# A decoder layer on eight cores: the attention sink as a 101st key of the transposed scores, and the row maximum in two bf16 terms

## The chip, the cores and the metric

The kernel runs on the 8 cores of one Trainium2 chip, every core with the same program and its own 4 of the 32 sequences; the cores exchange nothing. The metric is the device time of the slowest core, in microseconds.

## What is computed

One decoder layer: self-attention with rotary embedding and a sink, cross-attention to a short context, and a feed-forward part with fp8-like rounding. The change is in the softmax of the self-attention. T is 100 tokens, there are 32 heads of width 64 over 8 key-value heads:

```python
logits = einsum('bqhmd,bkhd->bhmqk', q, k) * SM_SCALE        # causal mask: -inf above the diagonal
m = max(logits, axis=-1)
e = exp(logits - m)
exp_sink = exp(s - m)                                        # s: one learned number for each head
w = e / (sum(e, axis=-1) + exp_sink)
out = einsum('bhmqk,bkhd->bqhmd', w, v)
```

The sink takes part in the denominator alone. The cross-attention has the same form without it.

## The kernel before

Each core handles its 4 sequences in two groups of 2 (`G = 2`, index `g`), and each sequence is a row block `b` of 100 tokens. All the work is cut into units such as `('M', 'a', b, j)`, and one hand-written table, `ORDER`, sets their sequence. Every engine walks the whole table and issues, in that sequence, only its own part of each unit. So each engine's queue, and that of the transfers that SyncE issues, is in the order of the table, and an instruction that waits holds up all behind it on its engine. PSUM is cut into three wide and two narrow slots that the units take in rotation, in the order of the table; a unit's slot is claimed by TensorE and freed by the engine that reads it last.

The self-attention of one row block (`kind` is "a") runs so:

- `M`, four units of 8 heads: scores with queries in rows, only to find the maximum. TensorE puts the causal mask into PSUM by a product with an identity (L543), adds Q K (L547), and VectorE reduces (L1225) into `mx`.
- `mT`, one unit: TensorE transposes the maxima to 32 heads x 100 queries (L687). VectorE writes minus the maximum as a sum of three bf16 terms into `MR`: the first from PSUM (L1233), the rest from PSUM (L1235), the second term (L1238, after it has freed the slot) and the third (L1240), both from SBUF. SyncE then copies the three rows of each head to rows 100 to 102 of `maskT_m` (L479), each transfer 32 pieces of 200 bytes into one row. VectorE computes sink minus scaled maximum (L1244, `sink_shift`), and ScalarE its exponential (L878, `sink_exp`).
- `S`, four units: scores with keys in rows. One product of `idb`, which has an identity of 100 rows and three rows of ones, with `maskT_m` (L563) puts in the mask and minus the maximum; L566 and L567 add K Q. ScalarE takes the exponential of the 100 x 800 block into `probs` (L872).
- `V`, four units: TensorE multiplies `probs` with V (L590). V carries a column of ones behind each head, so that the 65th output of each head is the sum of the exponentials. VectorE adds the exponential of the sink (L1255, `den`), takes the reciprocal (L1258) and multiplies (L1263).
- `OT`, `Y`: transposition (L601) and output projection (L519), with the residual added by VectorE (L1273).

The cross-attention (`kind` is "c", 16 heads) has the same units; its `mT` has the four VectorE operations and three transfers but no sink, and its `V` takes the reciprocal from PSUM (L1260).

Between these units lie others that the prediction touches: `qk` (projection of four heads, rotation on VectorE at L1209 and L1210 and on GpSimd at L1000 and L1001), `split` (halves of the rotated values, written to DRAM by SyncE at L452), `qload` (SyncE loads Q of 8 heads back, four transfers each, L471), `later` (masks, `idb` and the sinks are loaded, L438), `wsplit` (a weight piece split into two fp16 halves, L773 on ScalarE and L1119 on VectorE), and the rounding of the feed-forward weights (`mask rows`, `scale rows`, `round rows`, `turn rows`: L957, L970 and L975 on GpSimd). At the start VectorE waits for the constants (L1041), and GpSimd zeroes and fills the spare columns of V (L928 to L934).

## Time and profile before

| | us |
|---|---|
| median of 3 timed runs (lowest, highest) | 258.49 (258.11, 259.14) |
| span of the profiled execution, slowest core (core 2) | 255.3 |
| spans of all eight cores | 252.8 to 255.3 |
| busy on the slowest core: TensorE products | 188.6 (74%) |
| VectorE | 205.6 (81%) |
| ScalarE | 103.9 (41%) |
| GpSimd | 122.4 (48%) |
| chain that ended last, by engine (page of core 5) | VectorE 44%, TensorE 33%, GpSimd 11%, unexplained issue 10% |

The profiled execution's own time is not recorded apart from its span; the span runs from the first to the last instruction of one core, and the timed runs stand 3.2 us above it. Times inside the profile are counted from the start of the span. PE is TensorE, DVE VectorE, ACT ScalarE, POOL GpSimd, SPq the queue of transfers that SyncE issues. The granted clock is TensorE's, 1.00 for its full 2.4 GHz.

### The profile page before, as it was taken

To read this page: it belongs to the slowest core of one execution; us is meant where nothing else is said; L and a number is where in the kernel's file an instruction comes from. 1 tells how busy PE (TensorE), PEld (TensorE's weight loads), DVE (VectorE), ACT (ScalarE), POOL (GpSimd) and SP (SyncE) were. 2 spreads that over 40 slices of the span, in tenths; PEclk is the share of its full clock that TensorE was granted. 3 is DMA by queue.
4 is the path that set the end of the run, shared out by engine and by line. 5 is a ranking of instruction groups with operands and counts; after the bars stand their busy time and mean duration, and the time that the engine had idled before them with its cause. 6 is when DMAs were issued, how large, how long until landed. Compare 5 with 4: busy or idle time off the path is not lost.

```text
span 254.6 us, 4746 instructions; the slowest of 8 cores (252.8 to 255.3 us)
## 1 busy us (share of the span) xinstructions
PE 188.5 (74%) x1692; PEld 161.5 (63%) x1692; DVE 205.9 (81%) x437; ACT 104.5 (41%) x236; POOL 121.3 (48%) x125
## 2 busy tenths in 40 slices
PE   0049557576686999969999999999998797580703
PEld 0038353554475788969977889899988686460501
DVE  0499699999997999898889889656898686969581
ACT  3044373453184278652243744433531333332211
POOL 3234788668859867869541175134104226203000
PEclk9999965799998699995999999999999799866575
DMA  4996547884632028286410110200000000000001
GB/s 113 248 309 194 179 149 181 174 191 124 170 90 64 32 77 228 82 172 143 131 34 6 21 42 4 58 3 13 20 3 3 3 0 21 0 0 16 0 0 32
DMA packets 24416, 21.20 MB, mean 83 GB/s; under 512 B 16370, under 2 KB 20314, under 8 KB 24394
## 3 DMA queue, kind: packets, MB, share of 16 engines
q1 hardware_dynamic: 23850, 19.47, 29.0%
q0 software_dynamic: 544, 1.44, 2.2%
q8 instruction: 13, 0.21, 0.4%
q14 instruction: 9, 0.07, 0.1%
HBM read 15.88 MB, written 4.51 MB: 80 GB/s over the span
## 4 chain that ended last, share of the span: by engine, by line
DVE 44%; PE 33%; POOL 11%; issue 10%; ACT 2%; DVEq 0%; ACTq 0%; POOLq 0%
PE slot L519 7%; PE slot L590 7%; DVE rope L1209 5%; DVE rope L1210 4%; POOL rope_sums L1000 3%; DVE row_max_a L1225 3%; PE slot L743 2%; DVE split L365 2%; DVE wqk_lo L1119 2%; PE slot L571 2%; PE slot L543 2%; DVE ffn_rows L1079 2%; PE slot L563 2%; PE slot L601 2%; DVE ffn_rows L1133 1%
## 5 line engine op out<-in xcount | busy, mean ns | idle before, releaser
L519 PE MATMUL slot<-xT_hi,wqk_hi 128*128 128x200 f16 x80 | 23.5, 294 | 13.9 <-ACT rope L851 5.5
L590 PE MATMUL slot<-V,probs 100*100 100x68 f32 x256 | 27.8, 269 | 1.8 <-ACT probs L872 1.8
L590 PEld LDWEIGHTS slot<-V,probs 100*100 100x100 f32 x256 | 26.9, 184 | 2.7 <-issue 2.2
L1000 POOL TENSOR_TENSOR rope_sums<-rope 128x200 f32<-128x200 f32 x20 | 18.5, 923 | 16.8 <-DVE rope L1210 16.3
L970 POOL TENSOR_TENSOR ffn_rows<-ffn_rows 128x512 f32<-128x512 f32 (+2 forms) x8 | 11.6, 1450 | 27.1 <-DVE ffn_rows L1079 27.1
L519 PE MATMUL slot<-xT_lo,wqk_hi 128*128 128x200 f16 x80 | 23.5, 294 | 0.0
L519 PE MATMUL slot<-xT_hi,wqk_lo 128*128 128x200 f16 x80 | 23.4, 293 | 0.0
L1209 DVE TENSOR_TENSOR rope<-rope,cosT 128x400 f32<-128x400 f32 x20 | 16.7, 833 | 4.0 <-ACT rope L851 4.0
L519 PEld LDWEIGHTS slot<-xT_hi,wqk_hi 128*128 128x128 f16 x80 | 9.3, 117 | 16.1 <-ACT rope L851 6.1
L987 POOL TENSOR_TENSOR rstd<-var_eps,half 100x1 f32<-100x1 f32 (+1 forms) x10 | 7.4, 744 | 24.3 <-DVE var_eps L1158 24.3
L543 PE MATMUL slot<-maskM,idb 100*100 100x400 bf16 x48 | 16.9, 352 | 2.2 <-issue 2.2
L519 PE MATMUL slot<-wo_hi,attn_outT_hi 128*100 128x256 f16 x64 | 17.5, 273 | 0.0
L851 ACT ACTIVATE rope<-slot,bqk 128x200 f32<-128x200 f32 x40 | 14.8, 422 | 6.5 <-PE slot L519 6.5
L519 PE MATMUL slot<-wo_lo,attn_outT_hi 128*100 128x256 f16 x64 | 17.4, 272 | 0.0
L519 PE MATMUL slot<-wo_hi,attn_outT_lo 128*100 128x256 f16 x64 | 17.4, 272 | 0.0
L859 ACT ACTIVATE split<-rope_sums 128x400 f16<-128x400 f32 x20 | 10.6, 534 | 14.5 <-POOL rope_sums L1001 13.4
L1225 DVE TENSOR_REDUCE row_max_a<-slot 100x8 f32<-100x800 f32 x16 | 15.3, 981 | 0.6 <-PE slot L547 0.6
L872 ACT ACTIVATE probs<-slot 100x800 f32<-100x800 f32 x16 | 13.3, 841 | 5.0 <-PE slot L567 4.8
L1210 DVE TENSOR_TENSOR rope<-rope,sinT 128x400 f32<-128x400 f32 x20 | 15.0, 752 | 0.0
L661 PE MATMUL slot<-id,XN 100*128 100x100 f32 x16 | 2.9, 288 | 16.0 <-DVE XN L1166 16.0
L590 PE MATMUL slot<-XV,xprobs 100*100 100x68 f32 x128 | 12.8, 254 | 2.6 <-issue 2.6
L1001 POOL TENSOR_TENSOR rope_sums<-rope 128x200 f32<-128x200 f32 x20 | 14.7, 733 | 0.0
(205 smaller groups left out, 609.4 us busy)
## 6 DMA issues: line engine op xcount, KB each, us to landing
rotated_qk<-split SPq DMA_DIRECT2D x20, 200.0 KB, 2.4
QA<-rotated_qk SPq DMA_DIRECT2D x32, 100.0 KB, 3.0
XK<-in_woT SPq DMA_DIRECT2D x8, 256.0 KB, 3.7
QA<-in_wqkT SPq DMA_DIRECT2D x6, 256.0 KB, 7.5
maskT_m<-in_maskT SPq DMA_DIRECT2D x2, 625.0 KB
XK<-in_wqkT SPq DMA_DIRECT2D x4, 256.0 KB, 7.9
KA<-rotated_qk SPq DMA_DIRECT2D x8, 100.0 KB, 2.8
ffn_rows<-in_w_down SPq DMA_DIRECT2D x2, 352.0 KB, 3.3
```

Source lines behind the costliest of these rows:

```text
L519: ins = pe.matmul(out, a(x), b(y), start=(first and i == 0), stop=(last and i == len(pairs) - 1))
L543: pe.matmul(tile(at, *t)[0:T, k, 0:4 * T], idb[0:T, :], maskM[:], start=True, stop=False)
L590: ins = pe.matmul(tile(at, *t)[0:T, n // 4, (n % 4) * W:(n % 4) * W + W], PR[kind][:, p, n * T:(n + 1) * T], v, start=True, stop=True)
L851: ins = act.activation(ab[:, n % 2, h, :], tile(at, *unit)[:, 0, h * N:(h + 1) * N], ACT.Identity, bias=bqk[:, 2 * u + h:2 * u + h + 1])
L859: act.activation(R[n % 2][:, 0:2, :], rsum[:, n % 2, :, :], ACT.Copy).then_inc(rope_hi, 1)
L872: act.activation(PR[kind][:, j % 2 if kind == "a" else 0, :].rearrange("p (k n) -> p k n", k=2), tile(at, *unit)[0:T, :, 0:4 * T], ACT.Exp ...
L970: pool.tensor_tensor(w, w, wf[2][0:rows, 0:m * cols], ALU.subtract).then_inc(row_sub, 1)
L1000: pool.tensor_tensor(rsum[:, k, 0, :], abcos[:, k, 0, :], ab[:, k, 1, :], ALU.subtract)
L1001: pool.tensor_tensor(rsum[:, k, 1, :], abcos[:, k, 1, :], ab[:, k, 0, :], ALU.add).then_inc(rope_sum, 1)
L1209: dve.tensor_tensor(abcos[:, k], ab[:, k], cosT[:].unsqueeze(1).broadcast_to([P, 2, N]), ALU.mult)
L1210: dve.tensor_tensor(ab[:, k], ab[:, k], sinT[:].unsqueeze(1).broadcast_to([P, 2, N]), ALU.mult).then_inc(rope_rot, 1)
L1225: dve.tensor_reduce(mx[kind][b][:, 8 * j:8 * j + 8], ps[0:T, :, 0:4 * T].rearrange("p k (h n) -> p k h n", n=T), AX.X, ALU.max).then_inc(f ...
```

## The change

The sink becomes a 101st key. `idb` gets 105 rows and 101 columns: rows 100 and 101 are ones over all columns (minus the maximum, now in two terms), and rows 102 to 104 are zero over the 100 real keys and one in the last column. Behind these rows `maskT_m` holds the sink of each head, divided by the score scale and split into three bf16 terms. The first product of `S` thus writes 101 rows to PSUM, the last of which is sink minus maximum. The exponential runs over 101 partitions, and V gets a 101st row that is zero but for the ones of the sum columns. So the sum column of `V` comes out with the sink in it, and the separate shift, exponential and addition go.

A new unit `sinkT` prepares the sink rows once: TensorE transposes `sink_bc`, VectorE makes three terms in four operations, and SyncE copies them, three rows into each of the two `maskT_m` buffers. The second term of the maximum is written straight from PSUM, and the third is dropped, for both attentions.

```diff
-ZEROED = 3 + 1 + 3 * G
+MT = 2
+SK = 3
+KROWS = T + MT + SK
+ZEROED = 3 + 1 + 3 * G + 1
...
-    (0, ('M', 'a', 0, 0)), (0, ('qload', 2)), (1, ('qk', 0)), (1, ('qk', 1)), (0, ('ctxT',)), (0, ('qload', 3)),
+    (0, ('M', 'a', 0, 0)), (0, ('sinkT',)), (0, ('qload', 2)), (1, ('qk', 0)), (1, ('qk', 1)), (0, ('ctxT',)), (0, ('qload', 3)),
...
-        later = [(maskM[:], io["maskM"]), (idb[:], io["idb"]), (sink_bc[:], io["sinks"])]
+        later = [(maskM[:], io["maskM"]), (idb[0:T, 0:T], io["idb"][0:T]), (sink_bc[:], io["sinks"])]
+        later += [(idb[T:T + MT, 0:T // 2], io["idb"][T:T + MT, 0:T // 2]),
+                  (idb[T:T + MT, T // 2:T + 1], io["idb"][T:T + MT, 0:T // 2 + 1])]
+        later += [(idb[T + MT + k:T + MT + k + 1, 1:T + 1], io["idb"][T - 1:T]) for k in range(SK)]
@@ SyncE @@
+                elif what == "sinkT":
+                    sp.wait_ge(sink_rdy, 1)
+                    for m in MB["a"]:
+                        for k in range(SK):
+                            sp.dma_start(m[T + MT + k:T + MT + k + 1, :], SR[:, k, :]).then_inc(sink_ld, 16)
                 elif what == "later":
+                    sp.wait_ge(zeroed, ZEROED)
...
-                    wait_at(sp, mr_rdy[kind], g, G, b + 1)
+                    wait(sp, drained(at, *unit))
-                    for k in range(3):
+                    for k in range(MT):
@@ TensorE @@
-                    pe.matmul(out, idb[:], MB[kind][b][:, h0 * T:(h0 + 4) * T], start=True, stop=False)
+                    pe.matmul(tile(at, *t)[0:keys, k, 0:4 * T], idb[0:rows, 0:keys], MB[kind][b][:, h0 * T:(h0 + 4) * T],
+                              start=True, stop=False)
...
+                elif what == "sinkT":
+                    wait(pe, claim(at, *unit))
+                    pe.wait_ge(later_ld, 16 * len(later))
+                    pe.transpose(tile(at, *unit)[0:NH, 0, 0:T], sink_bc[:], id32[0:T, 0:T]).then_inc(full_sem(at, *unit), 1)
@@ ScalarE @@
-                elif what == "mT" and unit[1] == "a":
-                    wait_at(act, sm_rdy, g, G, b + 1)
-                    act.activation(es[b][:], sm[b][:], ACT.Exp).then_inc(es_rdy, 1)
@@ GpSimd @@
+                    pool.memset(idb[:], 0.0).then_inc(zeroed, 1)
+                    pool.wait_ge(fills, 2)
@@ VectorE @@
+            for v in V:
+                fill(dve.memset(v[96:T + 1, :, 0:NKV * VS], 0.0))
...
-                    dve.scalar_tensor_tensor(out=rest, in0=ps[0:nh, 0, 0:T], scalar=-1.0, in1=m[0:nh, 0, :],
-                                             op0=ALU.mult, op1=ALU.subtract).then_inc(free_sem(at, *unit), 1)
+                    dve.scalar_tensor_tensor(out=m[0:nh, 1, :], in0=ps[0:nh, 0, 0:T], scalar=-1.0, in1=m[0:nh, 0, :],
+                                             op0=ALU.mult, op1=ALU.subtract).then_inc(free_sem(at, *unit), 1)
+                elif what == "sinkT":
+                    step(dve.tensor_scalar(SR[:, 0, :], ps[0:NH, 0, 0:T], up, None, ALU.mult))
+                    dve.scalar_tensor_tensor(out=sink_rest[:], in0=ps[0:NH, 0, 0:T], scalar=up, in1=SR[:, 0, :],
+                                             op0=ALU.mult, op1=ALU.subtract).then_inc(free_sem(at, *unit), 1)
                     wait(dve, drained(at, *unit))
-                    step(dve.tensor_copy(m[0:nh, 1, :], rest))
+                    step(dve.tensor_copy(SR[:, 1, :], sink_rest[:]))
                     settled(g)
-                    dve.tensor_tensor(m[0:nh, 2, :], rest, m[0:nh, 1, :], ALU.subtract).then_inc(mr_rdy[kind], 1)
-                    if kind == "a":
-                        dve.scalar_tensor_tensor(out=sm[b][:], in0=mx["a"][b][:], scalar=-scale, in1=sink_bc[:],
-                                                 op0=ALU.mult, op1=ALU.add).then_inc(sm_rdy, 1)
+                    dve.tensor_tensor(SR[:, 2, :], sink_rest[:], SR[:, 1, :], ALU.subtract).then_inc(sink_rdy, 1)
...
-                    if kind == "a":
-                        wait_at(dve, es_rdy, g, G, b + 1)
-                        step(dve.tensor_tensor(den[:, j % 2].rearrange("p (k h) -> p k h", k=2), v[:, :, :, hd],
-                                                   es[b][:, 8 * j:8 * j + 8].rearrange("p (k h) -> p k h", k=2), ALU.add))
-                        settled(g)
-                        step(dve.reciprocal(rden[kind][:, j % 2], den[:, j % 2]))
-                    else:
-                        step(dve.reciprocal(r, v[:, :, :, hd]))
+                    step(dve.reciprocal(r, v[:, :, :, hd]))
```

How this moves instructions, at three places. First SyncE, from the last splits of group 0 (`rotated_qk<-split`) over the loads of Q for heads 16 to 31 (`QA<-rotated_qk`) to the rows of the first maximum (`maskT_m<-neg_max_a`). Before:

```order
L452 DMA rotated_qk<-split 128x800 x2
L471 DMA QA<-rotated_qk 32x8x200 x8
L452 DMA rotated_qk<-split 128x800
L428 DMA XK<-in_woT 128x512
L452 DMA rotated_qk<-split 128x800
L479 DMA maskT_m<-neg_max_a 1x32x100 x3
L452 DMA rotated_qk<-split 128x800
```

and with the change:

```order
L465 DMA rotated_qk<-split 128x800 x2
L445 DMA maskT_m<-sink_rows 1x32x100 x6
L484 DMA QA<-rotated_qk 32x8x200 x8
L465 DMA rotated_qk<-split 128x800
L432 DMA XK<-in_woT 128x512
L465 DMA rotated_qk<-split 128x800
L492 DMA maskT_m<-neg_max_a 1x32x100 x2
L465 DMA rotated_qk<-split 128x800
```

Six transfers of the sink rows, with a wait for VectorE ahead of them, now stand in front of the eight Q loads, and the rows of a maximum are two transfers and no longer three.

Second VectorE, from the maximum unit of row block 1 in group 0 to the first `V` unit and the weight piece behind it (`wo_lo`). Before:

```order
L1233 TENSOR_SCALAR neg_max_a<-slot 32x100
L1235 SCALAR_TENSOR_TENSOR mr_rest_a<-slot,neg_max_a 32x100
L1238 CAST neg_max_a<-mr_rest_a 32x100
L1240 TENSOR_TENSOR neg_max_a<-mr_rest_a,neg_max_a 32x100
L1244 SCALAR_TENSOR_TENSOR sink_shift<-row_max_a,sink_bc 100x32
L1255 TENSOR_TENSOR den<-slot,sink_exp 100x8
L1258 RECIPROCAL rden_a<-den 100x8
L1263 TENSOR_TENSOR attn_out<-slot,rden_a 100x512
L1119 SCALAR_TENSOR_TENSOR wo_lo<-XK,wo_hi 128x512
```

and with the change:

```order
L1254 TENSOR_SCALAR neg_max_a<-slot 32x100
L1256 SCALAR_TENSOR_TENSOR neg_max_a<-slot,neg_max_a 32x100
L1277 RECIPROCAL rden_a<-slot 100x8
L1280 TENSOR_TENSOR attn_out<-slot,rden_a 100x512
L1140 SCALAR_TENSOR_TENSOR wo_lo<-XK,wo_hi 128x512
```

The two operations on SBUF alone, the sink shift and the denominator are gone, and the `V` unit follows the second term directly.

Third VectorE behind the first reduction of group 0 (`row_max_a`), where the new unit stands ahead of the rotations of group 1 (`rope`), with the change:

```order
L1246 TENSOR_REDUCE row_max_a<-slot 100x8
L1262 TENSOR_SCALAR sink_rows<-slot 32x100
L1264 SCALAR_TENSOR_TENSOR sink_rest<-slot,sink_rows 32x100
L1267 CAST sink_rows<-sink_rest 32x100
L1269 TENSOR_TENSOR sink_rows<-sink_rest,sink_rows 32x100
L1230 TENSOR_TENSOR rope<-rope,cosT 128x400
L1231 TENSOR_TENSOR rope<-rope,sinT 128x400
```

Before, the rotation followed the reduction directly. TensorE's transposition for this unit takes a narrow PSUM slot, so that from there on every narrow unit of the table has the other of the two slots.

## Rows read from the trace of the kernel before

**Rows 1.** Windows: us, busy PE, PEld, DVE, ACT, POOL (instructions), granted clock, DMA share, GB/s
```profile
60.00:75.00 15.00, 10.75 (x113) 8.72 (x113) 14.77 (x26) 7.93 (x23) 11.52 (x14) 1.00 0.47 120
75.00:90.00 15.00, 11.50 (x71) 9.43 (x71) 13.35 (x23) 5.42 (x13) 13.42 (x13) 0.77 0.21 65
115.00:135.00 20.00, 19.05 (x172) 17.22 (x173) 17.32 (x39) 5.89 (x16) 13.25 (x13) 0.83 0.46 101
187.00:255.00 68.00, 42.16 (x360) 35.03 (x358) 49.80 (x117) 18.68 (x36) 14.48 (x13) 0.78 0.03 7
```

**Rows 2.** VectorE by line: busy us, mean ns, idle; last row: L1235, min/median/max ns
```profile
L1258 DVE RECIPROCAL rden_a<-den 100x8 f32<-100x8 f32 x16 | 3.2, 203 | 0.5
...
L1240 DVE TENSOR_TENSOR neg_max_a<-mr_rest_a,neg_max_a 32x100 bf16<-32x100 f32 x4 | 3.1, 779 | 0.1
...
L1255 DVE TENSOR_TENSOR den<-slot,sink_exp 100x8 f32<-100x8 f32 x16 | 2.6, 160 | 1.4 <-PE slot L590 0.8 <-issue 0.3
...
L1240 DVE TENSOR_TENSOR neg_max_c<-mr_rest_c,neg_max_c 16x100 bf16<-16x100 f32 x4 | 2.5, 632 | 0.1
...
L1238 DVE CAST neg_max_a<-mr_rest_a 32x100 bf16<-32x100 f32 x4 | 2.1, 536 | 0.1
...
L1238 DVE CAST neg_max_c<-mr_rest_c 16x100 bf16<-16x100 f32 x4 | 1.9, 485 | 0.1
...
L1244 DVE SCALAR_TENSOR_TENSOR sink_shift<-row_max_a,sink_bc 100x32 f32<-100x32 f32 x4 | 1.8, 440 | 0.0
...
L1260 DVE RECIPROCAL rden_c<-slot 100x8 f32<-100x8 f32 x8 | 1.6, 201 | 0.7 <-PE slot L590 0.7
...
L1235 DVE SCALAR_TENSOR_TENSOR mr_rest_a<-slot,neg_max_a x4: 249/250/250, 70.5 to 149.9; 32x100 f32<-32x100 f32 x4
```

**Rows 3.** Timeline of VectorE at the first row maximum: start us, us, engine, line
```profile
57.87 0.98 DVE L1225 TENSOR_REDUCE row_max_a<-slot 100x8 f32<-100x800 f32 x1
```

**Rows 4.** Chain that ended last, in order of time, at 191 us: start us, us, what
```profile
191.08 0.21 DVE neg_max_c L1238
```

**Rows 5.** SyncE: timeline, then row transfers and Q loads, min/median/max ns, us to landing
```profile
59.00 5.16 SPq L471 DMA_DIRECT2D QA<-rotated_qk  x8
...
L479 SPq DMA_DIRECT2D maskT_m<-neg_max_a x12: 509/584/623, 71.8 to 152.0; - x12
...
L471 SPq DMA_DIRECT2D QA<-rotated_qk x32: 303/444/2124, 45.0 to 127.1; - x32
...
DMA to landing us min/median/max: 3.0/3.6/5.6
```

**Rows 6.** Timelines of TensorE and VectorE at the last maximum unit of block 0
```profile
67.02 0.34 PE L543 MATMUL slot<-maskM,idb 100*100 100x400 bf16 x1 [0.89 <-issue]
...
67.36 1.87 DVE L1225 TENSOR_REDUCE row_max_a<-slot 100x8 f32<-100x800 f32 x2
```

**Rows 7.** Timelines at the two maximum units of group 0, VectorE and GpSimd
```profile
70.77 0.68 DVE L1238 CAST neg_max_a<-mr_rest_a 32x100 bf16<-32x100 f32 x1
...
84.05 1.27 POOL L970 TENSOR_TENSOR ffn_rows<-ffn_rows 128x512 f32<-128x512 f32 x1 [0.36 <-DVE ffn_rows L1079]
84.46 0.92 DVE L1238 CAST neg_max_a<-mr_rest_a 32x100 bf16<-32x100 f32 x1
85.40 1.27 POOL L975 TENSOR_TENSOR qT_tT<-ffn_rows,ffn 128x512 f16<-128x512 f32 x1
86.70 1.24 DVE L1244 SCALAR_TENSOR_TENSOR sink_shift<-row_max_a,sink_bc 100x32 f32<-100x32 f32 x1
```

**Rows 8.** Chain that ended last, at 134 us
```profile
134.59 1.26 DVE neg_max_a L1240
```

**Rows 9.** Timeline of VectorE at the start of the program
```profile
8.84 0.23 DVE L1041 CAST id<-id 128x128 f16<-128x128 f32 x1 [7.33 <-DMA bo_bc<-in_bo]
```

**Rows 10.** TensorE's wait ahead of 115 us, and the window of 116 us
```profile
115.34 0.79 PE L601 MATMUL slot<-id,attn_out 100*128 100x100 f32 x4 [2.35 <-DVE X L1273]
...
116.00:117.00 1.00, 1.00 (x8) 1.00 (x8) 1.00 (x3) 0.83 (x2) 1.00 (x1) 0.50 1.01 199
```

More of the change, by code:

```diff
@@ L126 @@
 )
-NARROW_TILES = ("xT", "qk", "v", "mT", "OT", "Y", "ctxT", "xq", "xk", "xv", "qT", "tT", "D", "turn rows")
+NARROW_TILES = ("xT", "qk", "v", "mT", "OT", "Y", "ctxT", "xq", "xk", "xv", "qT", "tT", "D", "turn rows",
+                "sinkT")
 WIDE_TILES = ("M", "S", "V", "G", "U", "count")
@@ L558, in scores @@
                 if j == 0:
-                    wait_at(pe, mb_ld[kind][b], g, 48, 48)
+                    wait_at(pe, mb_ld[kind][b], g, 16 * MT, 16 * MT)
+                    if kind == "a" and g == 0 and b == 0:
+                        pe.wait_ge(sink_ld, 2 * SK * 16)
+                rows, keys = (KROWS, T + 1) if kind == "a" else (T + MT, T)
                 for k in range(2):
@@ L1216, in part @@
                     wait(dve, filled(at, *unit))
-                    dve.scalar_tensor_tensor(out=V[i][:, unit[1], 0:NKV * VS].rearrange("p (h w) -> p h w", w=VS)[:, :, 0:HD],
+                    dve.scalar_tensor_tensor(out=V[i][0:T, unit[1], 0:NKV * VS].rearrange("p (h w) -> p h w", w=VS)[:, :, 0:HD],
                                              in0=ps[0:T, 0, :].rearrange("p (h d) -> p h d", d=HD), scalar=1.0 / WS,
@@ L1229, in part @@
                     _, kind, b, _ = unit
-                    nh, scale = KINDS[kind]
-                    m, rest = MR[kind][b], mr_rest[kind][0:nh, :]
+                    nh = KINDS[kind][0]
+                    m = MR[kind][b]
                     wait(dve, filled(at, *unit))
```

38 lines of the change are left out of this document (19 added, 19 removed).

## The prediction

> **What bounds the kernel now.** I read the windows by stage first, then the chain of work that ended last, then the timelines of the queues. Four stretches matter [rows 1]. From 60 to 75 us VectorE is busy 14.77 of 15 us and TensorE 10.75: VectorE sets the pace there. From 75 to 90 us TensorE runs at a mean granted clock of 0.77, partly at half speed. From 115 us it takes over (19.05 of 20), and up to 187 us it hardly waits. From 187 us to the end VectorE is busy 49.80 of 68 us and the chain alternates between it and short pieces of TensorE. So a microsecond taken from VectorE counts before 115 us and after 187 us, and counts only where TensorE waits in between. The span of the slowest core is 255.3 us and the median of the timed runs 258.49; I take the 3.2 us between them as unchanged and make the sum against 258.5. All rows are of that core.
>
> **What VectorE loses.** Six groups go [rows 2]: the third-term operations L1238 and L1240 of all eight row-maximum units (2.1 + 1.9 and 3.1 + 2.5 us), the sink shift L1244 (1.8) and the denominator addition L1255 (16 of them, 2.6). That is 14.0 us busy, but not 14.0 us of work. L1235, which reads PSUM, always takes 250 ns; L1238, which reads SBUF alone, has a mean of 536 and 485 ns. The difference is a stall beside GpSimd, and a stall can move to the next operation. I price each place by what stands behind it.
>
> **Step 1, the sink unit on VectorE (+1.1 us).** It stands behind the row maximum that ends at 58.85 us [rows 3]. Its first two operations are of the form of L1235 (0.25 us), the last two of the form of L1238 and L1240; where nothing disturbs it L1238 shows 0.21 us on the chain [rows 4], and I take 0.25 for both; with gaps of 0.03 us that is 1.1 us, so the rows are ready at about 59.95. Nothing hides it. The second quad of group 1 now needs the PSUM slot that this unit holds until VectorE reaches it, about 59.4 us; this delays TensorE, which idles near there anyhow, and adds at most 0.4 us to VectorE, which I leave to the range.
>
> **Step 2, the sink rows on SyncE's queue (in all +2.7 us at the last row maximum of row block 0).** This is the costly part. SyncE works in order, and the unit puts a wait for VectorE and six transfers ahead of the eight that load Q for heads 16 to 31. Before, these eight went out from 59.00 to 64.16 us [rows 5]. Now SyncE waits until 59.95 and issues six row transfers at 0.58 us (the median of the same kind, 584 ns), until 63.5. The eight Q loads then take 8 x 0.444 (their median) = 3.6 us, until 67.1, or 5.16 as before, until 68.7. The last Q load is thus issued 2.9 to 4.5 us late; a Q load lands 3.0 to 5.6 us after its issue. TensorE had been waiting for the old one: its fourth maximum unit starts at 67.02 after 0.89 us idle, 2.9 us after the last issue [rows 6]. Now it starts at about 70.0, and VectorE's reduction, which ran from 68.26 to 69.23 as the second of the pair at 67.36, starts at 70.9: +2.7 us, Step 1 included. Bounds are +1.1 (the loads are hidden) and +4.3. The row transfers of the maxima themselves fall from 24 to 16, but TensorE waited for them hardly at all, so I count nothing.
>
> **Step 3, the first two maximum units (-1.0 and -2.2 us).** In block 0 VectorE leaves out L1238, L1240 and L1244, 70.77 to 71.76 us: -1.0, leaving +1.7. In block 1 the same three took 84.46 to 87.9, -3.4 us, the first of them 0.92 and the last 1.24 us long, beside GpSimd working without a break [rows 7]. What follows them now is a V unit: a reciprocal and a product that read PSUM, 0.9 us, then the split of a weight piece, which reads two SBUF tensors. The last can inherit the rest of a GpSimd operation. L970 ends at 85.32 and L975 at 86.67, so I give back 1.2 us: -2.2 net, leaving -0.5. Bounds are -3.4 (nothing comes back) and -0.7 (only their own time counts). ScalarE had stood still there for the sink shift; that wait goes too, but TensorE, at half clock in that stretch, would not be ready earlier with the next scores.
> By the Trainium skill, SBUF — State Buffer, section "SBUF: two separate sides", a VectorE operation with two SBUF inputs or in a two-port mode and a GpSimd operation exclude each other for a whole instruction, and the loser blocks. This agrees with L1235 staying at 250 ns in the middle of L970. By that rule alone the V unit passes freely and the weight split inherits the stall; were it to win the lock instead, nothing would come back and the sum would be lower by 1.2 us.
>
> **Step 4, the V units (-0.7 us before 115 us, -0.2 after 187).** Each of the sixteen loses L1255 and the gap behind it, 0.18 us. The reciprocal now reads PSUM instead of SBUF; the same operation does this for the cross attention already, 201 ns against 203 [rows 2], so it costs nothing. Eight of them, 1.4 us, lie before 115 us; TensorE is nearly full from 90 us on, so I count half: -0.7, leaving -1.2 at 115 us. One is on the chain after 186 us: -0.2.
> By the Trainium skill, VectorE: DVE Perf Modes, section "The TRN2 errata", an operation from PSUM carries 120 fixed cycles and one from SBUF 58. By this rule each reciprocal would grow by 65 ns and the step would come out 1.0 us smaller in busy time. The trace does not bear it out for this form.
>
> **Step 5, from 115 us to the end (-0.9 and -0.4).** At 134 us the three operations took 1.6 us, 1.26 of them in L1240 [rows 8]; TensorE is the busier engine there and idled only briefly on both sides, so I count a little over half: -0.9, between 0 and -1.6. The cross-attention units later in this stretch are covered by TensorE: nothing, and -0.5 as the lower bound. At 191 us L1238 is on the chain with 0.21 us [rows 4], and behind it 0.14 to 0.25 of L1240: -0.4.
>
> **What costs nothing.** The two memsets of the extra V row (5 x 1040 numbers) and GpSimd's wait for them lie in the 7.33 us in which VectorE waits for constants until 8.84 us [rows 9]. The five small transfers of the identity go out with the mask loads, in a stretch in which SyncE runs ahead of its splits, and the wait ahead of them is long fulfilled. The mask product, the exponential and the V product get one more row or partition, not one more column, so their durations stay.
>
> **The sum.** +2.7 - 1.0 - 2.2 - 0.7 - 0.9 - 0.2 - 0.4 = -2.7 us, 258.5 - 2.7 = **255.8 us**. The bounds of Steps 2 and 3 move this by -2.8 and +3.1.
>
> **Rivals.**
> *A, slower: the late Q loads cool TensorE.* Without the Q loads TensorE idles from about 65.5 to 68 us and again until 70. After it idled 2.35 us until 115.34 us, the granted clock fell from 1.00 to 0.50, the lower of its two levels (1.2 GHz) [rows 10]; the mean of 0.83 from 115 to 135 us is 3.4 us of full clock lost, and the 0.77 from 75 to 90 us is 3.4 as well, so I price one such stretch at 3.2 us. If this comes on top and delays the first scores, the sum has +3.2, and Step 3's larger half is hidden under the slower TensorE (+2.2): 258.5 - 2.7 + 5.4 = 261.2 us. It decides as soon as the granted clock shows 0.50 between 68 and 76 us. Against it: the old low stretch after 80 us may then simply have moved forward.
> *B, no difference: the stalls move.* Only own durations are saved. Step 3 gives 0.7 + 0.7 instead of 3.2 (+1.8), Step 5 gives 0.3 instead of 0.9 (+0.6): 255.8 + 2.4 = 258.2 us. For it: GpSimd's own work does not shrink at all.
> *C, faster still: the wait at 115 us closes.* TensorE waits 2.35 us there for VectorE's residual sum and then runs at half clock. With VectorE 1.2 us earlier and TensorE later by what Step 2 pushed on, the wait falls to 1 us or below. TensorE idled 0.89 us ahead of 67.02 us [rows 6] and the mean clock from 60 to 75 us stayed 1.00. Then 3.2 us come back: 252.6 us.
> *D, the change does less than it says,* with savings only in stretches where TensorE is full: it has the time of B and is counted there.
>
> **Numbers.** Forecast 0.42, A 0.20, B 0.21, C 0.17. The range goes from C with a little of its own spread to just short of A: 252.0 to 260.5. About 0.5% (1.3 us) is what a measurement of this kernel can tell from no change. Faster by over 0.5%: C and nearly all of the forecast, 0.56. Within 0.5%: B and the forecast's upper end, 0.24. Slower by over 0.5%: A, 0.20.
>
> **What would show it.** In the new profile SyncE's six sink transfers should stand at 60 to 63.5 us and the last Q load at 67 or later; TensorE's fourth maximum unit should start near 70 us behind an idle of over 1 us; VectorE's first V unit should come about 1.7 us earlier than at 87.9, and the residual sum that TensorE waits for until 115.34 about 1.2 us earlier. Reciprocals of 200 ns show Step 4 right. I am wrong if the Q loads go out before 63 us, if the V unit starts later than 88 us, or if the granted clock shows another number of stretches at 0.50 than before.

## The result: 2% slower, and the profile after

The changed kernel takes 1.0204 times as long as the kernel before (95% interval 1.0174 to 1.0235). Its profiled execution took 264.5 us, with a span of 262.5 us on the slowest core (core 4); two more runs gave 263.2 and 263.4 us. In some runs, three of the changed kernel's six, one die shows a lower granted clock and takes several per cent longer, and all times, ratios and profiles from here on are of runs without that. The forecast was 255.8 us with a range up to 260.5: it missed, and on the wrong side. Of 258.5 us the loss is 5.3 us.

The windows of core 4, columns as in rows 1:

```profile
60.00:75.00 15.00, 10.02 (x82) 8.30 (x82) 11.30 (x19) 3.63 (x11) 11.36 (x15) 0.83 0.47 115
75.00:90.00 15.00, 11.47 (x89) 9.41 (x89) 10.53 (x17) 8.44 (x23) 5.78 (x7) 0.72 0.23 72
...
115.00:135.00 20.00, 17.82 (x165) 16.68 (x163) 16.50 (x31) 7.82 (x20) 14.04 (x13) 0.83 0.63 141
187.00:262.00 75.00, 49.02 (x422) 41.22 (x421) 54.56 (x124) 21.31 (x41) 15.25 (x14) 0.77 0.03 7
```

VectorE, the pace setter of the stretch from 60 to 75 us [rows 1], is busy 11.30 of 15 us there instead of 14.77, and TensorE's granted clock has fallen from 1.00 to 0.83. VectorE, TensorE and ScalarE are all less busy than before, and the work is late: a queue or a wait is to be looked for. SyncE's timeline shows it:

```profile
59.59 1.89 SPq L465 DMA_DIRECT2D rotated_qk<-split  x2
63.01 4.57 SPq L445 DMA_DIRECT2D maskT_m<-sink_rows  x6
67.78 3.88 SPq L484 DMA_DIRECT2D QA<-rotated_qk  x8
```

The eight Q loads end at 71.66 us; before, they ended at 64.16 [rows 5]. VectorE and TensorE of the same core (VectorE first) show who waits for them:

```profile
60.98 0.98 DVE L1246 TENSOR_REDUCE row_max_a<-slot 100x8 f32<-100x800 f32 x1
61.88 0.24 DVE L1262 TENSOR_SCALAR sink_rows<-slot 32x100 bf16<-32x100 f32 x1
62.15 0.25 DVE L1264 SCALAR_TENSOR_TENSOR sink_rest<-slot,sink_rows 32x100 f32<-32x100 f32 x1
62.44 0.20 DVE L1267 CAST sink_rows<-sink_rest 32x100 bf16<-32x100 f32 x1
62.67 0.25 DVE L1269 TENSOR_TENSOR sink_rows<-sink_rest,sink_rows 32x100 bf16<-32x100 f32 x1
...
73.30 0.99 DVE L1246 TENSOR_REDUCE row_max_a<-slot 100x8 f32<-100x800 f32 x1 [1.35 <-PE slot L560]
77.40 0.99 DVE L1246 TENSOR_REDUCE row_max_a<-slot 100x8 f32<-100x800 f32 x1 [3.11 <-PE slot L560]
```

```profile
72.38 0.34 PE L556 MATMUL slot<-maskM,idb 100*100 100x400 bf16 x1 [2.12 <-issue]
...
75.80 0.54 PE L556 MATMUL slot<-maskM,idb 100*100 100x400 bf16 x1 [1.21 <-issue]
```

TensorE's third maximum unit of block 0 starts at 72.38 us behind 2.12 us idle and its fourth at 75.80; the same mask product takes 0.34 us in the first and 0.54 in the second, with the granted clock at 0.50 from 73.2 us. But the first row of VectorE's fence matters as much: the first row maximum, which the forecast took as untouched, starts at 60.98 us instead of 57.87 [rows 3]. Over the eight cores its median went from 57.4 to 59.2 us. **About a third of the loss was there before the sink unit began.**

That part is found by going backwards through VectorE's rotations (`rope`, the product with `cosT`), of which the sixth starts at 36.0 us in both kernels and the seventh at 40.7 before and 42.6 after (medians of the cores). Between them stands GpSimd, with a gather (a transfer by row numbers, `DMA_INDIRECT`, that GpSimd issues itself) and the sums that the next rotation needs. The kernel before, core 2:

```profile
34.42 1.21 POOL L920 DMA_INDIRECT ffn_rows<-in_w_up,idx_d  x1 [0.30 <-issue]
35.65 1.18 POOL L987 TENSOR_TENSOR rstd<-var_eps,half 100x2 f32<-100x2 f32 x1
36.37 1.04 POOL L1000 TENSOR_TENSOR rope_sums<-rope 128x200 f32<-128x200 f32 x1
```

The changed kernel, core 4, GpSimd and then VectorE:

```profile
34.79 5.05 POOL L937 DMA_INDIRECT ffn_rows<-in_w_up,idx_d  x1 [0.30 <-issue]
39.86 0.74 POOL L1006 TENSOR_TENSOR rstd<-var_eps,half 100x2 f32<-100x2 f32 x1
```

```profile
34.07 0.18 DVE L1176 BATCH_NORM_AGGREGATE mv<-stats 100x2 f32<-100x6 f32 x1
34.52 0.18 DVE L1176 BATCH_NORM_AGGREGATE mv<-stats 100x2 f32<-100x6 f32 x1 [0.27 <-issue]
34.73 0.17 DVE L1179 TENSOR_SCALAR var_eps<-mv 100x2 f32<-100x2 f32 x1
34.81 0.57 DVE L366 TENSOR_TENSOR split<-rope_sums,split 128x400 f16<-128x400 f32 x1
...
38.32 0.68 DVE L1140 SCALAR_TENSOR_TENSOR wv_lo<-XK,wv_hi 128x512 f16<-128x512 f32 x1
42.34 0.96 DVE L366 TENSOR_TENSOR split<-rope_sums,split 128x400 f16<-128x400 f32 x1 [3.33 <-ACT split L880]
```

The gather that GpSimd issued in 1.21 us takes 5.05 and ends 0.84 us behind VectorE's row of eight operations from 34.81 to 39.00 us, which follow each other without a pause and all read two SBUF tensors. GpSimd's sums then come late, ScalarE's half of the split waits for them, and VectorE stands still for 3.33 us (the last row). On the even cores the gather is held like that, on the odd ones the operation behind it (0.96 and 3.91 us). On all eight cores of the kernel before the gather takes 1.20 to 1.25 us. This is not in the diff: nothing near it was changed. What stands ahead of it was: VectorE has two instructions more in its first microseconds, and the 0.27 us gap between its two aggregations is new.

### The profile page after: what moved, and what is told of

Its sections match the earlier page's. It is cut to its first block, busy times and chain, and to the rows that moved or that the text cites. A ratio compares the mean times of both kernels' runs of the same rounds, so it can differ in the third digit from the quotient of the medians.

```text
span 262.5 us, 4704 instructions; the slowest of 8 cores (254.3 to 262.5 us)
## 1 busy us (share of the span) xinstructions
PE 190.6 (73%) x1693; PEld 164.1 (63%) x1693; DVE 195.9 (75%) x407; ACT 104.0 (40%) x232; POOL 123.8 (47%) x126
## 4 chain that ended last, share of the span: by engine, by line
PE 48%; DVE 33%; issue 11%; POOL 5%; ACT 2%; DVEq 0%; ACTq 0%; POOLq 0%
PE slot L532 11%; PE slot L607 10%; PE slot L556 4%; DVE rope L1231 3%; DVE rope L1230 3%; PE slot L560 3%; PE slot L588 2%; PE slot L618 2%; PE slot L579 2%; PE slot L764 2%; DVE split L366 2%; PE slot L665 2%; PE slot L583 2%; DVE wo_lo L1140 2%; PE slot L584 2%
## 5 line engine op out<-in xcount | busy, mean ns | idle before, releaser
L532 PE MATMUL slot<-xT_hi,wqk_hi 128*128 128x200 f16 x80 | 24.3, 304 | 15.4 <-ACT rope L872 5.4
L607 PE MATMUL slot<-V,probs 101*100 101x68 f32 x256 | 25.0, 252 | 0.0
L607 PEld LDWEIGHTS slot<-V,probs 101*100 101x100 f32 x256 | 24.3, 169 | 0.5 <-issue 0.2
L1019 POOL TENSOR_TENSOR rope_sums<-rope 128x200 f32<-128x200 f32 x20 | 15.9, 797 | 18.2 <-DVE rope L1231 17.6
L532 PE MATMUL slot<-xT_hi,wqk_lo 128*128 128x200 f16 x80 | 24.5, 306 | 0.0
L532 PE MATMUL slot<-xT_lo,wqk_hi 128*128 128x200 f16 x80 | 24.5, 306 | 0.0
L556 PE MATMUL slot<-maskM,idb 100*100 100x400 bf16 x48 | 19.6, 407 | 3.3 <-issue 3.3
L1230 DVE TENSOR_TENSOR rope<-rope,cosT 128x400 f32<-128x400 f32 x20 | 14.4, 721 | 6.2 <-ACT rope L872 5.8
L894 ACT ACTIVATE probs<-slot 101x800 f32<-101x800 f32 x16 | 13.3, 838 | 5.7 <-PE slot L584 5.7
L560 PEld LDWEIGHTS slot<-KA,QA 128*100 128x100 f16 x128 | 13.9, 162 | 2.6
## 6 DMA issues: line engine op xcount, KB each, us to landing
XK<-in_woT SPq DMA_DIRECT2D x8, 256.0 KB, 4.1
QA<-in_wqkT SPq DMA_DIRECT2D x6, 256.0 KB, 7.5
XK<-in_wqkT SPq DMA_DIRECT2D x4, 256.0 KB, 7.8
```

Source lines behind the costliest of these rows:

```text
L532: ins = pe.matmul(out, a(x), b(y), start=(first and i == 0), stop=(last and i == len(pairs) - 1))
L556: pe.matmul(tile(at, *t)[0:T, k, 0:4 * T], idb[0:T, 0:T], maskM[:], start=True, stop=False)
L560: ins = pe.matmul(tile(at, *t)[0:T, k, h * T:(h + 1) * T], QA[:, head, columns(b)], KA[:, head // 4, columns(b)], start=False, stop=(h == 3))
L607: ins = pe.matmul(tile(at, *t)[0:T, n // 4, (n % 4) * W:(n % 4) * W + W], PR[kind][:, p, n * T:(n + 1) * T], v, start=True, stop=True)
L894: act.activation(PR[kind][:, j % 2 if kind == "a" else 0, :].rearrange("p (k n) -> p k n", k=2), tile(at, *unit)[0:keys, :, 0:4 * T], ACT. ...
L1019: pool.tensor_tensor(rsum[:, k, 0, :], abcos[:, k, 0, :], ab[:, k, 1, :], ALU.subtract)
```

## The experiments

All ratios are to the kernel before, measured on the same chip in the same series. Differences of ratios are turned into microseconds with 258.5 us; their intervals leave each such difference uncertain by about 1.1 us or more (an estimate from the intervals of two ratios, for instance of 1.0091, 1.0060 to 1.0122, and 0.9967, 0.9936 to 0.9998). Two theories stood at the start. *Transfers:* the six sink rows ahead of the Q loads are the loss. *Start:* the changed first 20 us hold up GpSimd, and the clock follows.

**e1_late_sink**

```
-(0, ('M', 'a', 0, 0)), (0, ('sinkT',)), (0, ('qload', 2)), ...
+(0, ('M', 'a', 0, 0)), (0, ('qload', 2)), ...
-(0, ('M', 'a', 0, 2)), (0, ('turn rows', 0)),
+(0, ('M', 'a', 0, 2)), (0, ('sinkT',)), (0, ('turn rows', 0)),
```

> The changed kernel with the sink unit (PE transposition, four VectorE operations, six row transfers) moved behind both Q loads and the third max unit of block 0; nothing else differs. In the changed kernel the six transfers took 4.5 us of SyncE between 60.3 and 67.6 us, right ahead of the eight Q loads. Theory 'transfers': they are most of the loss; here the second group of Q loads starts at about 60 instead of 66 us, the fifth row maximum comes near 69.5 instead of 74.8 us (median of the cores), the half-clock time between 40 and 110 us falls from 20.5 towards 10 us, and the kernel takes 253 to 257 us. Theory 'start': the changed first 40 us are the cause (GpSimd held up at 34 us, first row maximum 1.8 us late at 59.2 us, and the clock follows), and the transfers cost only their own 4.5 us at a place with slack; then the fifth maximum comes at 71 to 72 us, the half-clock time stays above 15 us, and the kernel takes 259 to 262 us.

Ratio 1.0059 (1.0024 to 1.0095), 260.3 us. The Q loads went out at 60.0 us and the fifth row maximum came at 71.8; TensorE's half-clock stretches that begin between 40 and 110 us sum up to 23.9 us (median of the cores), though the loads are in time: all numbers of the theory "start". The place of the unit was worth 3.7 us all the same, so each theory had a part.

**e2_no_sink_rows**

```
-(0, ('sinkT',)), ...
-rows, keys = (KROWS, T + 1) if kind == "a" else (T + MT, T)
+rows, keys = (T + MT, T + 1) if kind == "a" else (T + MT, T)
```

> The changed kernel without the sink unit at all: no transposition, no split of the sink, no six transfers, and the mask product takes 102 rows instead of 105. It leaves the sink out of the computation (its key counts as a sink of zero); all else of the change stays. Against the late-sink run it shows what the unit costs at its late place: by both theories under 1.5 us. Theory 'transfers': 252 to 256 us. Theory 'start': 258 to 261 us, with the first row maximum at 59 us and GpSimd's operation at 34 us still held for 3.9 to 5 us.

0.9947 (0.9913 to 0.9980), 258.0 us, GpSimd held on all cores. The unit at its late place still cost 2.9 us: both theories had it under 1.5.

**e3_before_start**

```
+for v in V: fill(dve.memset(v[96:T + 1, :, 0:NKV * VS], 0.0))
+pool.memset(idb[:], 0.0).then_inc(zeroed, 1)
+pool.wait_ge(fills, 2)
+sp.wait_ge(zeroed, ZEROED)
+later += [(idb[a:b, c:d], io["idb"][a:b, c:d]) for a, b, c, d in ...]
```

> The kernel before with only what the change does in the first 20 us: a row more for V with the two VectorE fills of 0.93 us, the fill of idb on GpSimd and its wait for two fills, SyncE's wait for them ahead of the late constants, and idb loaded in six pieces. Nothing of the sink or the maximum is changed. Theory 'start': GpSimd's second gather or the operation behind it is held for 3.9 to 5 us at about 34 us on every core, the first row maximum comes at 59 instead of 57.4 us, the half-clock time between 40 and 110 us grows by 3 us or more, and the kernel takes 260 to 264 us. Theory 'transfers': no difference, 257.5 to 259 us, the first row maximum within 0.3 us of 57.4 us.

1.0072 (1.0036 to 1.0108), 261.0 us. GpSimd was held on every core (5.05 us even, 3.92 odd), the first row maximum came at 59.4 us. The half-clock sum grew by 3.4 us. The start is a loss of its own.

**e4_two_terms** (a second and a third time as **e16_two_terms** and **e18_two_terms**)

```
-dve.scalar_tensor_tensor(out=rest, ...)
-step(dve.tensor_copy(m[0:nh, 1, :], rest)); settled(g)
-dve.tensor_tensor(m[0:nh, 2, :], rest, m[0:nh, 1, :], ALU.subtract)
+dve.scalar_tensor_tensor(out=m[0:nh, 1, :], ...)
-for k in range(3):
+for k in range(2):
```

> The kernel before with only the row maximum in two bf16 terms: VectorE's copy and subtraction and one of three row transfers go, in each of the eight max units; the sink stays where it was. Both theories say the same: nothing moves before 69 us; from there each max unit's rows are ready 0.7 to 1 us earlier. My forecast had this as a third of the gain of the max units and of the VectorE time; 256.5 to 258.3 us, and the first V unit 1 us earlier than in the kernel before.

0.9839 (0.9779 to 0.9899), 255.0 us: more than forecast. Again 0.9834 (0.9791 to 0.9877) and 0.9858 (0.9817 to 0.9899).

**e7_poolfill and e5_late_poolfill**, the 2 x 2 of start and place:

```
-for v in V: fill(dve.memset(v[96:T + 1, :, 0:NKV * VS], 0.0))
+for v in V: pool.memset(v[96:T + 1, :, 0:NKV * VS], 0.0).then_inc(zeroed, 1)
```

> The changed kernel with V's 101st row filled by GpSimd instead of by two VectorE instructions; the sink unit stays where the change puts it. Theory 'start', in the form that two instructions more in VectorE's program shift it by about 0.3 us against GpSimd at 33 us, and that GpSimd is then shut out for 3.9 to 5 us: without them the second gather takes 0.95 to 1.25 us and the operation behind it about 0.7 us on every core, the seventh rope operation starts at 40.7 instead of 42.6 us, the first row maximum at 57.4 instead of 59.2 us, and the kernel takes 258 to 261 us (the six transfers' share of the loss is left). Rival: the shift comes from SyncE's wait and the six idb pieces, or from GpSimd's own; then the stall is still there and the kernel takes what the changed one takes, 263 to 264 us.

> The changed kernel with both: V's 101st row filled by GpSimd, and the sink unit behind the Q loads and the third max unit. If the two losses are separate and add, 1.2 to 2 us of the first row maximum and 3 to 4 us of the sink unit's place both come back: 254.5 to 257.5 us, the first row maximum at 57.4 us and the fifth at 69 to 70 us. If the place alone matters, 259 to 261 us as in the late-sink run.

1.0091 (1.0060 to 1.0122) and 0.9967 (0.9936 to 0.9998). With the fills off VectorE the gather takes 1.20 to 1.24 us and the operation behind it 0.73 on all cores; the first row maximum comes at 57.0 and 57.3 us. So the start costs 2.9 us at the place that the change gives the sink unit and 2.4 at the late one, the place 3.7 and 3.2: within their uncertainty the two add. In the profile of e5 (core 6, VectorE, then SyncE) one sees what the unit costs even behind the Q loads:

```profile
67.92 0.24 DVE L1262 TENSOR_SCALAR sink_rows<-slot 32x100 bf16<-32x100 f32 x1
...
68.47 1.31 DVE L1267 CAST sink_rows<-sink_rest 32x100 bf16<-32x100 f32 x1
69.82 0.25 DVE L1269 TENSOR_TENSOR sink_rows<-sink_rest,sink_rows 32x100 bf16<-32x100 f32 x1
...
72.22 0.25 DVE L1256 SCALAR_TENSOR_TENSOR neg_max_a<-slot,neg_max_a 32x100 bf16<-32x100 f32 x1
```

```profile
70.24 3.78 SPq L445 DMA_DIRECT2D maskT_m<-sink_rows  x6
74.14 1.15 SPq L492 DMA_DIRECT2D maskT_m<-neg_max_a  x2
```

It takes 2.15 us of VectorE there instead of 1.04, because the cast of 0.20 us takes 1.31, and the maximum's own rows, ready at 72.47, wait for the queue until 74.14. That the whole late cost of 2.9 to 4.3 us comes from these two isn't shown.

**e8_early_poolfill, e11_early_dvefill, e12_early_tiny4**: the unit at 20 us, where SyncE is idle, with three lengths of VectorE's program.

```
-(0, ('later',)), (0, ('wsplit', 6)),
+(0, ('later',)), (0, ('sinkT',)), (0, ('wsplit', 6)),
```

> The changed kernel with GpSimd filling V's 101st row and the sink unit right behind the late constants, at about 20 us, with a semaphore of its own for the sinks' load. SyncE issued nothing between 18.5 and 28.2 us in the run without the sink rows, so its six transfers of 0.6 to 0.76 us have nothing behind them there, and the late-sink run still lost 3 us against the run without the unit (end 256.7 against 253.3 us). Theory 'the unit costs only by what stands behind it': 252 to 255 us, below the kernel with two terms alone (255.0 us) or level with it. Rival 'phase': any unit put into the first 40 us shifts VectorE against GpSimd again; then the second gather or the operation behind it is held for 3.9 us or more and the kernel takes 256 to 260 us.

> The changed kernel with the sink unit right behind the late constants, V's 101st row still filled by VectorE: two VectorE instructions more than the early run with GpSimd's fills, which was stalled. If the stall comes and goes with the number of instructions ahead of 33 us, it may be gone here: second gather 0.95 to 1.25 us and the operation behind it under 1.2 us, and then 252 to 255 us; if held, 256 to 260 us. I have no ground to say which; either settles whether the number alone decides.

> The early-sink kernel with GpSimd's fills and four unused one-element fills more on VectorE at the start: the third number of instructions ahead of 33 us for the same work. Free of the stall: 252 to 255 us, first row maximum at 57 to 57.8 us. Stalled: 256 to 260 us, first row maximum at 59 us or later.

257.5 us (two runs, no interval), 257.9 (0.9956, 0.9913 to 1.0000) and 257.4 us (0.9922, 0.9877 to 0.9967). The rival "phase" was right: the gather is held, for 4.68 to 4.75 us, with all three lengths. The number of instructions alone doesn't decide, though. In e11 seven cores were held and core 3 was not, with the same instructions:

```profile
34.19 0.57 DVE L366 TENSOR_TENSOR split<-rope_sums,split 128x400 f16<-128x400 f32 x1
34.68 0.57 DVE L1231 TENSOR_TENSOR rope<-rope,cosT 128x400 f32<-128x400 f32 x1
```

```profile
34.51 4.72 POOL L938 DMA_INDIRECT ffn_rows<-in_w_up,idx_d  x1 [0.31 <-issue]
```

```profile
33.51 0.57 DVE L366 TENSOR_TENSOR split<-rope_sums,split 128x400 f16<-128x400 f32 x1
34.02 0.57 DVE L1231 TENSOR_TENSOR rope<-rope,cosT 128x400 f32<-128x400 f32 x1
```

```profile
33.80 1.12 POOL L938 DMA_INDIRECT ffn_rows<-in_w_up,idx_d  x1 [0.27 <-issue]
```

The first two are core 2 (VectorE, GpSimd), the last two core 3. GpSimd's gather begins 0.32 us behind VectorE's first operation on the one and 0.29 on the other; on core 3 the second operation starts 0.02 us later, and the gather passes. Counted from the start of the gather, the second operation comes at 0.22 us on core 3 and at 0.16 to 0.20 us on the seven held cores; in the kernel before and in e7, where every gather passes, it comes at 0.28 to 0.33. One core is one case, but the order fits. Core 3 has the shortest span of the eight, 247.9 us against 249.4 to 256.0.

**e6_two_fills and e9_two_tiny**: which part of the start.

```
+for v in V: fill(dve.memset(v[96:T + 1, :, 0:NKV * VS], 0.0))
```

for e6, and for e9

```
+for k in range(2): fill(dve.memset(pad[:, k:k + 1], 0.0))
```

> The kernel before with only the two VectorE fills of V's 101st row and GpSimd's wait for two fills, no idb pieces and no wait of SyncE. Theory 'start' in the form of the two VectorE instructions: the stall of GpSimd at 34 us on all cores, first row maximum at 59 to 59.4 us, 260 to 262 us as with the whole start of the change. Rival (idb pieces or SyncE's wait shift the load order): first row maximum at 57.4 us and 257.5 to 259 us.

> The kernel before with two more VectorE instructions at its start, fills of one element each, that nothing waits for and nothing uses; the 0.93 us that the change's two fills took are not there. Theory 'number of instructions': the 0.34 us gap between the two aggregations at 33.5 us comes with the number of instructions ahead of them, so it is there again, GpSimd's second gather or the operation behind it is held for 3.9 us or more, the first row maximum comes at 59 to 59.6 us, and the kernel takes 260 to 262 us. Rival 'duration': it was the fills' 1.9 us or GpSimd's wait for them; then no stall, the first row maximum at 57.0 to 57.6 us, and 257.5 to 259 us.

261.2 us (1.0106, 1.0068 to 1.0144) for e6. For e9 there are two runs, 259.8 and 261.9 us, beside 258.8 for the kernel before: two fills of one element that nothing uses cost about 2.0 us, without an interval. GpSimd is held on all eight cores, and the first row maximum comes at 59.4 us. Core 1 of e9, VectorE and GpSimd:

```profile
33.05 0.18 DVE L1158 BATCH_NORM_AGGREGATE mv<-stats 100x2 f32<-100x6 f32 x1
33.50 0.18 DVE L1158 BATCH_NORM_AGGREGATE mv<-stats 100x2 f32<-100x6 f32 x1 [0.26 <-issue]
```

```profile
33.73 0.96 POOL L921 DMA_INDIRECT ffn_rows<-in_w_up,idx_d  x1 [0.27 <-issue]
34.72 3.91 POOL L988 TENSOR_TENSOR rstd<-var_eps,half 100x2 f32<-100x2 f32 x1
```

The gap of 0.26 us and the 3.91 us of an odd core are those of the changed kernel. The idb pieces and SyncE's wait, which e9 doesn't have, aren't needed for it.

**e15_two_fills_wait and e13_early_wait**: is it VectorE that shuts GpSimd out?

```
 elif what == "split" and (g, unit[1]) not in POOL_SPLITS:
+    if (g, unit[1]) == (0, 2): dve.wait_ge(ln_rstd[1], 2)
     rope_lo_half(dve, g, unit[1])
```

> The kernel before with the two VectorE fills (261.2 us, GpSimd held at 34 us) and one wait more: VectorE's lower half of rope group 2, at 34.1 us, waits until GpSimd has written the second layer norm's rstd. VectorE then pauses 1.5 to 2 us from 33.9 us and GpSimd meets no VectorE operation. Theory 'GpSimd is shut out as long as VectorE's operations follow each other without a pause': the second gather takes 0.95 to 1.25 us and the operation behind it 0.7 to 0.8 us on all eight cores, the seventh rope operation starts within 1 us of 40.7 instead of at 43 us, the first row maximum comes before 58.6 us, and the kernel takes 257.5 to 260 us. Rival 'it is something else about the gather, its DMA or its descriptors': the gather or the operation behind it still takes 3.9 us or more with VectorE idle, and the kernel takes 261 us or more.

> The early-sink kernel with GpSimd's fills (257.8 us, held on all cores) and the same wait of VectorE for GpSimd's rstd. By the theory the stall goes on all cores and with it about 2 of the 2.4 us by which its first row maximum is late: first row maximum at 57 to 58.5 us, 254 to 256.5 us. By the rival it stays at 257.5 us or more.

Core 1 of e15, VectorE and GpSimd:

```profile
33.37 0.18 DVE L1158 BATCH_NORM_AGGREGATE mv<-stats 100x2 f32<-100x6 f32 x1 [0.25 <-issue]
33.58 0.23 DVE L1161 TENSOR_SCALAR var_eps<-mv 100x2 f32<-100x2 f32 x1
35.37 0.58 DVE L365 TENSOR_TENSOR split<-rope_sums,split 128x400 f16<-128x400 f32 x1 [1.55 <-POOL rstd L988]
```

```profile
33.61 0.96 POOL L920 DMA_INDIRECT ffn_rows<-in_w_up,idx_d  x1 [0.27 <-issue]
34.59 0.74 POOL L988 TENSOR_TENSOR rstd<-var_eps,half 100x2 f32<-100x2 f32 x1
```

The gap is still there, and with VectorE standing still the gather takes 0.96 us and the next operation 0.73 to 0.74 on all sixteen cores of the two kernels. So it is VectorE's series that holds GpSimd. It repairs little of the time, 1.0044 (1.0012 to 1.0076) against 1.0106 for e15, and 0.9917 (0.9878 to 0.9955) with 257.1 us for e13, both above the range that I had put down: VectorE's pause costs 1.55 us itself, and the first row maximum came at 58.9 and 58.8 us, later than I had expected.

**e10_no_sink_poolfill, e17_no_unit, e14_two_term_sink**: is the 101st key worth it? The first two are the same kernel, e2 with GpSimd's fills, and leave the sink out; e14 splits the sink in two terms (two VectorE operations, four transfers) and places it behind ('wload', 14).

> The changed kernel with V's 101st row filled by GpSimd and without the sink unit and its six transfers; it leaves the sink out of the computation (its key counts as a sink of zero). VectorE's program is then as long as before up to 70 us, so no stall at 34 us. What is left of the change is the two-term maximum and the 101st key with its shorter V units. If the shorter V units (a 0.21 us addition and the wait for the sink's exponentials gone, eight ScalarE exponentials gone) are worth what I forecast, it takes 252 to 253.7 us, 1.3 to 3 us less than with two terms alone (255.0 us). If VectorE's shorter chain there is hidden, 254.5 to 255.5 us.

> The changed kernel with GpSimd's fills and without the sink unit (it leaves the sink out, as before), beside the two-term kernel on one chip and in five rounds. What separates the two is the 101st key with the shorter V units, and nothing else that costs. If Step 4 of my forecast (0.9 us) holds, the ratio is 0.3 to 0.6% below that of the two-term kernel; if VectorE's shorter V units are hidden, the two ratios agree within 0.2%.

> The changed kernel with three things together: V's 101st row filled by GpSimd, the sink in two bf16 terms instead of three (two VectorE operations instead of four, four row transfers instead of six), and the unit behind the second block's first max unit, where SyncE issued nothing between 65.7 and 71 us. VectorE's program up to 60 us is as long as before, so no stall at 34 us. It should keep most of what the kernel without the unit had (254.05 us) and pay 0.5 us of VectorE: 253.5 to 256 us. If the transfers at their new place meet the rotated-Q store at 71 us or the max rows at 72 us, 256 to 258 us.

Without the unit 0.9801 (0.9715 to 0.9887), and beside the two-term kernel on one chip 0.9845 (0.9792 to 0.9899) against 0.9858. That is 0.13% below, on the side that I had written down for "hidden". From the first row maximum to the end the median core takes 191.7 and 192.9 us, the two-term kernel 193.9, 193.7 and 194.8. Both point to a small gain of the shorter V units, 0.3 to 1.8 us, and the intervals don't prove one. e14 took 0.9899 (0.9863 to 0.9936), 255.6 us, beside 0.9834 (0.9791 to 0.9877), 255.2 us, for two terms on the same chip. It is the cheapest kernel with the sink as a key that I tried, and it doesn't beat the two terms alone; that it is slower, by 1.7 us by the ratios and 0.4 by the medians, is likely and not proved, as the intervals just overlap.

## Why the prediction was wrong, step by step

The ratios give the balance: two terms -4.1 us, the shorter V units -0.4 to -1, the sink unit even at a late place +2.9 to +4.3, its place ahead of the Q loads +3.2 to +3.7, GpSimd's hold-up +2.4 to +2.9. With the middle of each this is +4.9 us; +5.3 were measured. Nearly all these parts are steps of one path of runs (e4, e10, e5, e7, the changed kernel), so they must add up to about the whole: the balance shares the loss out and tests nothing.

- **"What costs nothing" failed outright.** I wrote that the two fills lie in VectorE's 7.33 us wait for constants. They do: the cast behind them still starts at 8.6 us (median; 8.8 before). But 25 us later VectorE meets GpSimd at another moment, and that costs 2.4 to 2.9 us. Rows 7 and 9 couldn't show it. The rows at 34 to 39 us of the kernel before, which the forecast doesn't use, show a gather that already takes 1.20 to 1.25 us beside VectorE's series, against 0.96 with VectorE paused (e15).
- **Step 1 held for the unit's own time and not for its PSUM slot.** The four operations took 1.04 us against 1.1 (61.88 to 62.92). But the step left the slot that the unit takes to the range, with "at most 0.4 us" on VectorE. TensorE's second quad of group 1, which ran ahead of the first reduction before, now waits for the slot until VectorE has read it (TensorE, then VectorE):

```profile
62.46 0.26 PE L532 MATMUL slot<-xT_hi,wqk_hi 128*128 128x200 f16 x1 [3.81 <-DVE sink_rest L1264]
```

```profile
65.03 0.58 DVE L1230 TENSOR_TENSOR rope<-rope,cosT 128x400 f32<-128x400 f32 x1 [1.14 <-ACT rope L872]
```

  The wait of 3.81 us is the same on all eight cores, and in e7; before, TensorE idled 2.21 us in this stretch, and with the unit at the late place (e1, e5) it idles 1.3 to 2.4 us there and nothing waits for the unit's slot. The second and third row maximum, which don't need the late Q loads, come 5.96 us behind the first instead of 3.92 (medians), 1.0 us more than the unit's own time. What of the 3.2 to 3.7 us of the place is this slot and what the queue wasn't tried apart.
- **Step 2 is the term that was mis-sized.** Counted from the first row maximum, which is 3.1 us late on core 4, the forecast has the six transfers end at 66.6 us, the Q loads at 70.2 to 71.8, TensorE's fourth unit at 73.1 and the reduction at 74.0. Measured: 67.58 (one of the six transfers took 1.38 us; their median is 0.59), 71.66, 75.80 and 77.40. The queue was right within 1 us. The receiving end was not: I let only the fourth unit wait, while the third waits for the same loads (2.12 us idle), and I took 2.9 us from the last issue to TensorE's start where 4.14 passed. +2.7 became +6.7 on this measure: the kernels with and without the unit (e7 and e10, each its slowest core) have the fourth reduction at 74.14 and 67.35 us (it is the second of a pair, and one takes 0.9), with the first at 57.04 and 56.95; by the medians of the eight cores it is +5.3.
- **Rival A's sign came, and its cause doesn't hold as I wrote it.** The granted clock was at 0.50 somewhere between 68 and 76 us on five of the eight cores, on two before; the half-clock stretches that begin between 40 and 110 us went from 10.2 to 20.5 us (median), and with the start mended they are still 20.5 with the unit (e7) and 13.7 without it (e10). I blamed the late Q loads. But with the unit behind them, where they are all issued by 64.9 (e1) and 63.0 us (e5), the sum is 23.9 and 20.5 us, and the window shows 0.50 on eight and seven cores. In the four kernels with the three-term unit among these row maxima, late loads or not, the sum is 20.5 to 23.9 us, in all others 10.2 to 17.1. Which wait of the unit costs the clock stays open. The sign isn't sharp either: the two-term kernel e4, at 255.0 us, shows 0.50 in that window on five cores. By A's price the sum would have been 261.2: the right side, still 2.6 us short, about what the unforeseen stall costs. "Another number of stretches at 0.50" was also one of my signs of being wrong, and it came: four between 40 and 110 us (median) instead of two.
- **Step 3 held, and more than that.** From block 1's first maximum operation to the first V product the median core takes 0.7 us instead of 3.6, and 1.0 with two terms alone (e4). The 1.2 us that the forecast gave back at the weight split didn't come there: it takes 0.68 us on seven of eight cores. On core 4 the V unit follows the maximum within 0.1 us:

```profile
93.58 0.25 DVE L1256 SCALAR_TENSOR_TENSOR neg_max_a<-slot,neg_max_a 32x100 bf16<-32x100 f32 x1
93.76 0.18 DVE L1277 RECIPROCAL rden_a<-slot 100x8 f32<-100x8 f32 x1
```

  It stands at 93.76 us and not at the forecast 86.2, past the 88 us that I had named as a sign of being wrong. Of the 7.6 us, 3.1 were there at the first row maximum, and most of the rest is what Step 2 missed. The two-term maximum alone gained 4.1 us, where Steps 3 and 5 together had 4.5: it takes two of the three stalled operations (L1238, L1240) out of each unit. It speaks against rival B too, in which the stalls only move and these steps give 2.1.
- **Step 4**: the reciprocal reads PSUM at the old price, the grouped rows of VectorE after:

```profile
L1277 DVE RECIPROCAL rden_a<-slot 100x8 f32<-100x8 f32 x16 | 3.2, 202 | 3.7 <-PE slot L607 3.5
...
L1277 DVE RECIPROCAL rden_c<-slot 100x8 f32<-100x8 f32 x8 | 1.6, 202 | 1.8 <-PE slot L607 1.8
```

  202 ns, 203 before [rows 2]. That part is right; the 0.9 us it was to bring lie inside what the runs can't tell from nothing. The idle time ahead of the V units grew from 1.4 us [rows 2, the additions] to 3.7: part of what VectorE saves there it now waits for TensorE.
- **Step 5** was right about the stall (the 1.26 us operation of rows 8 is gone, 0.24 and 0.25 remain) and can't be separated in time. TensorE's wait, at 115.34 us before, shrank from 2.35 [rows 10] to 1.69 us, at 122.82, and the half-clock time behind it stayed at 6.8 us: rival C didn't come.

## What to carry to other kernels

Instructions put into an idle stretch aren't free: they can move the moment at which two engines that hold each other up meet later on. Read the first place behind them where the two meet, and measure the edit there alone. A transfer that is put ahead of loads on an in-order queue delays every consumer of those loads, and a unit that is put into a rotation of buffers makes the next user of its buffer wait, so price the whole group of waits and every resource that the unit takes, not the last wait of one queue. Take a change apart: of this one the smallest part, two terms instead of three, is worth 1.4 to 1.7% (255.0 to 255.8 us), and all the rest of it costs more than it brings.

## What the runs showed of the hardware that I had not expected

- GpSimd can be shut out by VectorE for a whole series of operations, not only one. Eight operations with two SBUF inputs in a row (4.2 us) held a gather's issue of 0.96 us for 5.05 us, or a 0.73 us operation for 3.91; with VectorE paused neither was held. The Trainium skill, SBUF — State Buffer, section "SBUF: two separate sides", has the lock held for one instruction, with the loser blocked, and adds that GpSimd can't write its descriptors while VectorE runs an operation in a two-port mode. The trace agrees with such a lock and shows more: GpSimd didn't get in between any two of the eight VectorE operations.
- Who gets in can hang on hundredths of a microsecond: the same program passed on one core (1.12 us) and stalled on seven (4.71 to 4.75), with the second VectorE operation 0.22 us behind the gather's start on the one and 0.16 to 0.20 on the seven.
- Two unused one-element fills cost about 2.0 us of 259 (two runs). A gap in VectorE's stream moves with them: with two instructions more it is 0.26 us, between the two aggregations; without them it isn't there, and the next split starts 0.23 us behind `var_eps`; with the early sink unit (e11, core 2) only 0.08 us behind it. What the gap comes from was not tried and stays open.
- Small operations stretch by their place: the same cast took 0.20 us at 62 us in the changed kernel and 1.31 us at 68 us in e5.
